# Edge convolution: rows scaled on ScalarE, a three-term dot product in one reduction, two messages straight from PSUM

## What was changed

ScalarE multiplies the gathered rows of each tile by the first edge attribute into a new buffer `xy` (four activations of 128x128 in a group). VectorE makes the messages m0 and m2 as one product each of the weights in PSUM and `xy`; the intermediate for m1 shrinks from 256 to 128 numbers in a group's partition, the intermediate `wy` is gone, and the sum of three products is one reduction instead of two additions. The order of the vector instructions changes with it.

```diff
@@ -504,8 +504,8 @@
         apart = sb("c_apart", [P, 2, QT, P])
         hot = sb("c_hot", [P, 2, QT, P])
         msg = sb("c_msg", [P, 2, QT, W0])
-        we = sb("c_we", [P, QT, 2 * MUL])
-        wy = sb("c_wy", [P, QT, MUL])
+        xy = sb("c_xy", [P, 2, QT, C])
+        we = sb("c_we", [P, QT, MUL])
         vy = sb("c_vy", [P, QT, 3 * MUL])
         dot = sb("c_dot", [P, QT, MUL])
         out = sb("c_out", [P, 2, QT, W0])
@@ -525,6 +525,7 @@
         hot_ok = sem("c_hot_ok")
         dve = sem("c_dve")
         zeroed = sem("c_zeroed")
+        xy_ok = sem("c_xy_ok")
         msg_ok = sem("c_msg_ok")
         summed = sem("c_summed")
         added = sem("c_added")
@@ -637,6 +638,17 @@
                 nc.scalar.activation(hot[:, b, :, :], apart[:, b, :, :], ACT.Relu, bias=g.one[:, 0:1],
                                      scale=-1.0).then_inc(hot_ok, 1)
 
+            def scale(i, u):
+
+                j, b = i * U + u, u % 2
+                act.wait_ge(gathered[u % 4], 16 * QT * (2 * i + u // 4 + 1))
+                if not early(i, u, 2):
+                    act.wait_ge(msg_ok, j - 1)
+                for k in range(QT):
+                    last = nc.scalar.activation(xy[:, b, k, :], x_src[:, u % 4, k, :], ACT.Copy,
+                                                scale=g.y[:, bass.ds(j * QT + k, 1), 0])
+                last.then_inc(xy_ok, 1)
+
             def step(i, u):
                 if not late(i, u, 1):
                     if u + 1 < U:
@@ -644,6 +656,7 @@
                     else:
                         silu(i + 1, 0)
                 one_hot(i, u)
+                scale(i, u)
                 if not early(i, u, 3):
                     store(*back(i, u, 3))
 
@@ -661,16 +674,15 @@
 
         @block.vector
         def _(v):
-            STEPS = 8
+            STEPS = 4
 
             def step(i, u):
                 j = i * U + u
                 b = u % 2
                 w = ps_w[b][:, :, :].rearrange("p k (m c) -> p k m c", m=4)
                 x = x_src[:, u % 4, :, :].rearrange("p k (m c) -> p k m c", m=4)
-                y = g.y[:, bass.ds(j * QT, QT), :]
-                y0 = y[:, :, 0:1].broadcast_to([P, QT, MUL])
-                y3 = y[:, :, 1:4].unsqueeze(3).broadcast_to([P, QT, 3, MUL])
+                x0 = xy[:, b, :, :].rearrange("p k (m c) -> p k m c", m=4)
+                y3 = g.y[:, bass.ds(j * QT, QT), 1:4].unsqueeze(3).broadcast_to([P, QT, 3, MUL])
                 o = msg[:, b, :, :]
                 done = [0]
                 there = not early(i, u, 2)
@@ -696,25 +708,21 @@
                 add(0)
                 v.wait_ge(mixed, j + 1)
 
-                n_we = sig(v.tensor_tensor(we[:, :, :].rearrange("p k (m c) -> p k m c", m=2), w[:, :, 0:2, :],
-                                           x[:, :, 0:1, :].broadcast_to([P, QT, 2, MUL]), ALU.mult))
-                n_wy = sig(v.tensor_tensor(wy[:, :, :], w[:, :, 2, :], y0, ALU.mult))
+                n_we = sig(v.tensor_tensor(we[:, :, :], w[:, :, 1, :], x[:, :, 0, :], ALU.mult))
                 add(1)
                 after(n_vy)
-                n_d = sig(v.tensor_tensor(dot[:, :, :], vy[:, :, 0:MUL], vy[:, :, MUL:2 * MUL], ALU.add))
+                n_d = sig(v.tensor_reduce(dot[:, :, :], vy[:, :, :].rearrange("p k (m c) -> p k c m", m=3), AX.X,
+                                          ALU.add))
                 after(n_we)
-                n_m0 = sig(v.tensor_tensor(o[:, :, 0:MUL], we[:, :, 0:MUL], y0, ALU.mult))
                 v.tensor_tensor(o[:, :, 2 * MUL:5 * MUL].rearrange("p k (m c) -> p k m c", m=3),
-                                we[:, :, MUL:2 * MUL].unsqueeze(2).broadcast_to([P, QT, 3, MUL]), y3, ALU.mult)
+                                we[:, :, :].unsqueeze(2).broadcast_to([P, QT, 3, MUL]), y3, ALU.mult)
                 add(2)
+                v.wait_ge(xy_ok, j + 1)
+                v.tensor_tensor(o[:, :, 0:MUL], w[:, :, 0, :], x0[:, :, 0, :], ALU.mult)
+                v.tensor_tensor(o[:, :, 5 * MUL:8 * MUL].rearrange("p k (m c) -> p k m c", m=3),
+                                w[:, :, 2:3, :].broadcast_to([P, QT, 3, MUL]), x0[:, :, 1:4, :], ALU.mult)
+                add(3)
                 after(n_d)
-                n_d2 = sig(v.tensor_tensor(dot[:, :, :], dot[:, :, :], vy[:, :, 2 * MUL:3 * MUL], ALU.add))
-                after(n_wy)
-                n_m2 = sig(v.tensor_tensor(o[:, :, 5 * MUL:8 * MUL].rearrange("p k (m c) -> p k m c", m=3),
-                                           wy[:, :, :].unsqueeze(2).broadcast_to([P, QT, 3, MUL]), x[:, :, 1:4, :],
-                                           ALU.mult))
-                add(3)
-                after(n_d2)
                 n_m3 = sig(v.tensor_tensor(o[:, :, MUL:2 * MUL], w[:, :, 3, :], dot[:, :, :], ALU.mult))
                 assert done[0] == STEPS
                 after(n_m3)
```

## What the kernel has to compute

```python
h = silu(edge_scalar_attr @ Wfc1 * (1.0 / np.sqrt(NSC)))
w = (h @ Wfc2 * (1.0 / np.sqrt(HID))).reshape(-1, 4, MUL)
es = xs1[edge_src]
ev = xv1[edge_src]
ys = edge_attr[:, 0]
yv = edge_attr[:, 1:4]
m0 = w[:, 0] * es * ys[:, None]
m3 = w[:, 3] * jnp.einsum('eui,ei->eu', ev, yv) * INV_SQRT3
m1 = w[:, 1][:, :, None] * es[:, :, None] * yv[:, None, :]
m2 = w[:, 2][:, :, None] * ev * ys[:, None, None]
edge_features = jnp.concatenate([m0, m3, m1.reshape(ne, 3 * MUL), m2.reshape(ne, 3 * MUL)], axis=1)
mid = jax.ops.segment_sum(edge_features, edge_dst, num_segments=n)
```

## The kernel as it stood

| what | value |
|---|---|
| profiled execution, its own time | 5199.85 us |
| its span | 5198.1 us |
| mean granted TensorE clock | 0.858 |
| busy: VectorE / TensorE matmul / GpSimd / ScalarE | 79% / 72% / 70% / 33% |
| from 1000 to 1500 us, inside the convolution: VectorE, TensorE, GpSimd, ScalarE busy | 417.79, 393.56, 384.15, 213.24 us |

### One profiled run, no edit

The page is one execution under the profiler, slowest core; times in us unless marked ns, Lnnn a source line. Parts: engine busy times, 40 slices in busy tenths (PEclk is TensorE's granted clock), DMA queues, the critical chain, the costliest instruction groups (busy, mean ns, idle before and its releaser), DMA issues. The chain is left out here.

```text
span 5198.1 us, 102058 instructions
## 1 busy us (share of the span) xinstructions
PE 3757.7 (72%) x17661; PEld 2934.9 (56%) x17661; DVE 4106.2 (79%) x10871; ACT 1691.1 (33%) x4033; POOL 3662.2 (70%) x3821
## 2 busy tenths in 40 slices
PE   6777777777778777777666766767767676763887
PEld 4555555555555555555565655666656665662665
DVE  4888888888888888876588888888788888883887
ACT  4444444444444444435211111111111111111776
POOL 3777777777777777741577777777777777772676
PEclk8898888888898888889888888888888888886999
DMA  6665445454454444456677777777777777772221
GB/s 196 195 196 171 149 154 155 151 155 153 151 158 151 154 154 151 154 156 194 181 220 216 218 223 219 217 218 222 217 216 224 219 215 215 219 214 75 67 71 51
DMA packets 1040004, 914.02 MB, mean 176 GB/s; under 512 B 147571, under 2 KB 956199, under 8 KB 1039951
## 3 DMA queue, kind: packets, MB, share of 16 engines
q0 software_dynamic: 134992, 334.41, 23.0%
q10 hardware_dynamic: 439632, 340.91, 20.0%
q1 hardware_dynamic: 465327, 238.13, 15.8%
HBM read 516.21 MB, written 396.77 MB: 176 GB/s over the span
## 5 line engine op out<-in xcount | busy, mean ns | idle before, releaser
L612 POOL DMA_INDIRECT c_x<-table_f,c_idx x1664 | 1673.2, 1006 | 559.9 <-issue 507.0
L1185 POOL DMA_INDIRECT e_qv<-table_qv,e_idx x1664 | 1655.2, 995 | 526.2 <-issue 494.2
L771 PE MATMUL c_ps_s<-c_msg,c_hot 128*128 128x256 f32 x3328 | 1019.7, 460 | 481.6 <-DVEq L721 450.4
L771 PEld LDWEIGHTS c_ps_s<-c_msg,c_hot 128*128 128x128 f32 x3328 | 707.5, 223 | 750.3 <-DVE c_out L731 600.5
L1374 PE MATMUL e_ps_o<-e_rhs,e_hot 128*128 128x144 f32 x3328 | 661.9, 338 | 511.3 <-DVE e_out L1258 330.1
L1374 PEld LDWEIGHTS e_ps_o<-e_rhs,e_hot 128*128 128x128 f32 x3328 | 520.1, 218 | 640.2 <-DVE e_out L1258 589.0
L731 DVE SCALAR_TENSOR_TENSOR c_out<-c_out,same_block,c_ps_s 128x256 f32<-128x256 f32 x1664 | 785.8, 472 | 7.0 <-DMA table_sums<-c_out 6.5
L1258 DVE SCALAR_TENSOR_TENSOR e_out<-e_out,same_block,e_ps_o 128x144 f32<-128x144 f32 x1664 | 600.8, 361 | 219.8 <-DMA table_sums<-e_out 73.7
L1197 ACT ACTIVATE e_hot_t<-e_ps_t 128x512 f32<-128x512 f32 x416 | 247.4, 595 | 1170.1 <-PE e_ps_t L1344 1111.1
L1355 PE MATMUL e_ps_k<-e_keys,e_hot_t 128*128 128x128 f32 x3328 | 564.9, 326 | 3.6 <-DMA e_keys<-table_k 3.6
L624 ACT ACTIVATE c_hid<-c_ps_h 128x256 f32<-128x256 f32 x416 | 159.4, 383 | 1198.5 <-PE c_ps_h L751 1166.2
(11 more groups left out here) (237 smaller groups left out, 4588.7 us busy)
## 6 DMA issues: line engine op xcount, KB each, us to landing
table_sums<-c_out ACTq DMA_DIRECT2D x416, 512.0 KB
table_sums<-e_out ACTq DMA_DIRECT2D x416, 288.0 KB
e_keys<-table_k SPq DMA_DIRECT2D x1664, 64.0 KB
c_attr<-in_attr SPq DMA_DIRECT2D x1664, 4.0 KB
c_x<-table_f,c_idx POOLq DMA_INDIRECT x1664
e_qv<-table_qv,e_idx POOLq DMA_INDIRECT x1664
table_resets<-reset SPq DMA_DIRECT2D x8, 1664.0 KB, 7.4
e_reset<-table_resets SPq DMA_DIRECT2D x104, 128.0 KB
```

Source lines behind the costliest of these rows:

```text
L612: gp.indirect_dma_start(x_src[:, u % 4, k, :], None, g.f0, bass.IndirectOffsetOnAxis(ap=idx[:, h, c:c + 1], axis=0)).then_inc(gathered[u % ...
L771: last = nc.tensor.matmul(ps_s[u % 2][k // 2][:, W0 * (k % 2):W0 * (k % 2) + W0], hot[:, u % 2, k, :], msg[:, u % 2, k, :], start=True, st ...
L1185: gp.indirect_dma_start(qv[:, h, c, :], None, g.qv, bass.IndirectOffsetOnAxis(ap=idx[:, h, c:c + 1], axis=0)).then_inc(gathered[h][q], 16)
```

## Timing with the edit

Run time stayed within half a per cent, down by 0.28%.

The kernel with the change takes 5181.65 us (median of nine runs, 5173.43 to 5186.46) against 5195.99 us (nine runs) before it: a ratio of 0.9972, 95% interval 0.9962 to 0.9982. That is about 14 us less where 59 us had been forecast; the time lies inside the range, the gain is a quarter of the forecast.

A forecast was written before the change was run, and what follows sets the result against it. GpSimd was taken to bound the convolution, about 2,190 of 5,198 us, the only stage changed. Of 109 us excess in its gathers, 60 were taken off, giving 5138 us as likeliest, range 5092 to 5198.

The forecast's parts named there:

- GpSimd bounds the stage, and less vector work by itself brings nothing: Convolution stage: removed vector instructions shorten only VectorE's 0.94 us wait for gathered rows, at most about 0.4 us a group.
- nothing but 0.30 us of issue ends a wait of GpSimd: Convolution, four gathers a group: each has 0.30 us of issue ahead of it, and nothing else ends GpSimd's wait.
- 60 of 109 us of excess would go: Convolution's 1664 gathers: mean 1.006 us against mostly 0.94 makes 109 us excess; moving the 384-wide product was taken to remove 60.
- The new place of the product: Convolution group: the 384-wide product starts at about 1.9 us and ends at 2.5, leaving some 0.1 of 0.35 us hold-up.
- the gather's place: Convolution group: phase locked, vector work starts when the last gather lands, so the group's last gather starts 2.26 us into it.
- ScalarE's scaled rows come in time except where TensorE's clock is low, and VectorE's idle time hides most of that: Convolution: ScalarE's four added activations, about 1.26 us a group, end before VectorE wants them, except at low TensorE clock.
- late rows, as a way to end slower: Convolution: late rows shift vector work, the product again starts just before a gather; 67 us more, 5265 us; slower 0.10.

## Afterwards

### Why the prediction was wrong in size and right in direction

**The main cause of the gain.** GpSimd's indirect gathers bound the convolution, and a vector product of two SBUF operands holds up a gather that starts while it runs. The change takes such moments away: the 1664 gathers took 1673.2 us before and 1622.0 us after. With nothing changed but where two products read their weights, from PSUM in place of SBUF, the kernel before fell to 0.9882 of its time and its gathers to 1600.6 us. In the trace before, 194 of 200 gathers that began during the 384-wide product of L707 took over 1.0 us, and none of 472 that began during the running sum, which reads PSUM. The gain is only 14 us, because late scaled rows and the rest of the program took back 31.7 of the 51.2 us in the profiled execution.

The Trainium skill, "SBUF — State Buffer", section "Who interferes with whom", says that a vector instruction with two SBUF inputs contends with a GpSimd instruction that reads SBUF and that the one issued second is blocked; for a gather issued second the trace agrees (0.94 us when it starts first, 1.29 to 1.36 us when it starts just behind the product). For a product issued second it does not show the same: 23 products of L707 began less than 0.05 us behind a gather and took 0.57 us in the mean, 0.59 at most, against 0.55 otherwise, not the gather's 0.94. On reductions, which the section calls free of it, the trace agrees (none of 163 gathers over 1.0 us). The section also infers that such a product does not hold up descriptor generation; these indirect gathers are held up, and the measurement decides.

**GpSimd bounds the stage, and less vector work by itself brings nothing: right.** The step said that taking small instructions from VectorE would only shorten its wait. (Its remark that nothing but 0.30 us of issue ends a wait of GpSimd leaves out one wait of 52.9 us for indices ahead of the first gather; it is the same in both kernels.) With sizes and number of vector instructions unchanged and two operands moved, 5138.17 us were measured beside 5197.36; the mechanism is when and from where VectorE reads, not how much it does.

**60 of 109 us of excess would go: about right in size, partly by luck.** 51.2 us went. That a gather is held until the product ends came true. The new place of the product was also met, 1.99 us behind the start of the group's vector work where about 1.9 had been reckoned. But the gather's place was taken as fixed, at 2.26 us, and it is not: in the steady stretch the new kernel alternates between two phases, with the product 0.25 us or less ahead of the gather (1.11 us) in one group and behind its start in the next. A forecast of the same kind for the reduction alone, put in place of the two additions in the kernel before, put its gain at nothing, and it measured 0.9937 of the time before, with 45.8 us less in the gathers.

**ScalarE's scaled rows come in time except where TensorE's clock is low, and VectorE's idle time hides most of that: this is the step that failed.** VectorE waited 192.6 us for them, in 194 of 416 groups, and the forecast had no term for it. The scaling stood behind the zero-one matrix in ScalarE's order, and that closed a loop over two groups: messages, sums, weights and hidden layer on TensorE, then hidden layer, matrix and scaling on ScalarE, then the messages of the group after next. One turn from 1204.95 us to 1215.20 us is 10.25 us, 5.1 us a group, as long as four gathers take with their pauses (5.12 us), so nothing is lost there. Between 227 and 500 us a turn took 10.4 to 10.5 us (why it is longer there was not tried); there VectorE's backlog reached GpSimd through the gather buffers, which come free when the messages are made. Of the 22.4 us by which its pauses grew, 18 lie in that stretch. With the scaling moved ahead of the matrix, and nothing else changed, the wait was 2.6 us, the pauses were back at their old sum, and the ratio was 0.9944 instead of 0.9972. With the dependence cut, so that VectorE read the unscaled rows, it was 0.9932. The prediction did name late rows, as a way to end slower, but through the product's place against the gather; the loss came through GpSimd's wait for messages.

**The sum had no term for the rest of the program.** The stages behind the convolution took about 9 us more in the profiled execution, 5.7 us of them in the attention's gathers. In the profiles of the five experiments, which leave these stages alone too, the same difference was 4 to 16 us, and the attention's gathers took 2 to 11 us more than before. All six lie on one side, but of the kernel before there is one profile. Whether that is chance or a cost that comes with the convolution ending earlier was not settled.

So 51.2 us gained, 22.4 given back by the wait, 9.3 elsewhere: 19.5 us in the profiled execution, 14 us in the medians. Scaling on ScalarE and the products of its rows from PSUM brought nothing on top of the reduction: the reduction alone is at 0.9937 (0.9917 to 0.9958), below the whole change, and with the scaling moved ahead the whole change only comes level with it (0.9944).

### What to carry to other kernels

Where GpSimd's indirect gathers bound a stage, look for gathers longer than the shortest ones and at the vector instruction running when they start; here an instruction that read one operand from PSUM (0 of 472 gathers over 1.0 us), or a reduction (0 of 163), left them alone. Work moved to an idle engine is not free if its result is wanted within the same step: its place in that engine's order decides, and a sum of busy times does not show the loop. Judge the parts of a change one by one, since here one part alone beat the whole.

### What the runs showed of the hardware that was not expected

The wait for scaled rows also went with a lower granted clock of TensorE. Windows from 1000 to 2000 us (us, then busy time and number of PE, PEld, DVE, ACT, POOL, then granted clock, DMA share, GB/s), of the kernel before, the kernel after and the one with the scaling first:

```profile
1000.00:2000.00 1000.00, 783.45 (x2662) 556.30 (x2663) 835.75 (x2470) 428.95 (x1137) 768.32 (x761) 0.87 0.50 153
```

```profile
1000.00:2000.00 1000.00, 821.93 (x2730) 592.52 (x2730) 826.16 (x2150) 662.34 (x1951) 761.70 (x781) 0.83 0.53 158
```

```profile
1000.00:2000.00 1000.00, 775.08 (x2738) 549.10 (x2736) 827.31 (x2152) 687.87 (x1957) 761.66 (x782) 0.90 0.52 157
```

For nearly the same number of matmuls the clock was 0.83 with the wait and 0.90 without it, so TensorE spent more of the time at 1.2 instead of 2.4 GHz, and its busy time was 47 us longer. With the wait TensorE idled 1.83 us once in two groups, and eight matmuls right behind that took 3.52 us against 1.99 us in the other group; these matmuls are part of the very loop that makes the wait. In this stretch 98 of 195 groups had such slow matmuls (over 2.8 us) with the wait, 64 of 191 in the kernel before and 40 of 195 with the scaling first. An idle time of that length does not settle it: with the scaling first, eight matmuls behind 1.78 us of idle time took 1.99 us. Why the clock falls more often with that rhythm was not tried.
